# Masked attention pooling with layer norm: GpSimd's spreads issued in pairs around its products, and two of a tile's 25 rows scored by TensorE

## The edit

For tiles 0 to 29, TensorE turns rows 6 and 7 with a matmul against the identity into PSUM, ScalarE copies the four turned rows of a pair of tiles to SBUF, TensorE multiplies them with w as a column, and ScalarE copies the scores out. VectorE keeps 15 rows and GpSimd 8. In the last pair tile 30 stays at 16 and 9 rows; tile 31 goes from 19 and 6 to 18 and 7. GpSimd's spreads come in odd steps only, one ahead of the products and one behind them (in the last step, between them). ScalarE takes the exponentials after 4 rows instead of after the first part, VectorE's chain starts after 5 rows instead of 6, and for the last tile mask and maximum become one instruction.

```diff
@@ -36,9 +37,16 @@
     LATE = 26
     LATE_LOADS = ((0, 12), (12, ROWS))
     LAST_LOADS = ((0, 9), (9, 17), (17, 22), (22, ROWS))
-    POOL_PARTS = ((7, 12), (12, 16))
-    LAST_POOL_PARTS = ((3, 6), (6, 9))
+    POOL_PARTS = ((8, 12), (12, 16))
+    LATE_POOL_PARTS = ((7, 12), (12, 16))
+    LAST_POOL_PARTS = ((3, 7), (7, 10))
+
+    EXPS_BEHIND = 4
     POOL_ROWS = 9
+
+
+    PE_ROWS = (6, 7)
+    TURNED = len(PE_ROWS)
 
     END_SPREADS = ((0, 5), (5, 14), (14, ROWS))
...
+    def in_last_pair(g, i):
+        return isinstance(g, int) and pair_of(g, i) == LAST_PAIR
+
     def pool_parts_of(g, i):
-        return LAST_POOL_PARTS if is_last(g, i) else POOL_PARTS
+        return LAST_POOL_PARTS if is_last(g, i) else LATE_POOL_PARTS if in_last_pair(g, i) else POOL_PARTS
+
+    def pe_rows_of(g, i):
+        return () if in_last_pair(g, i) else PE_ROWS
 
     def dve_rows_of(g, i):
         parts = pool_parts_of(g, i)
-        return [j for j in range(ROWS) if not parts[0][0] <= j < parts[-1][1]]
+        return [j for j in range(ROWS) if not parts[0][0] <= j < parts[-1][1] and j not in pe_rows_of(g, i)]
...
@@ -299,20 +322,18 @@
             pool.wait_ge(zeros_written, 1 + BUFS)
             pool.wait_ge(w_rep_ready, 1)
 
-            def multiply(g, i):
-                if since(g, i, 2):
+            def multiply(g, i, n):
+                parts = pool_parts_of(g, i)
+                lo, hi = parts[n]
+                if n == 0 and since(g, i, 2):
                     pool.wait_ge(act_scores, tile(g, i) - 1)
-                waited = -1
-                for lo, hi in pool_parts_of(g, i):
-                    k = load_with(g, i, hi - 1)
-                    if k > waited:
-                        wait_landed(pool, g, i, k)
-                        waited = k
-                    first = pool_parts_of(g, i)[0][0]
-                    pool.tensor_tensor(pool_prods[:, i % 2, lo - first:hi - first, :],
-                                       xs[i % SLOTS][:, lo:hi, :],
-                                       w_rep[:, :].unsqueeze(1).to_broadcast([P, hi - lo, D]),
-                                       ALU.mult).then_inc(prods_ready, 1)
+                k = load_with(g, i, hi - 1)
+                if n == 0 or k > load_with(g, i, lo - 1):
+                    wait_landed(pool, g, i, k)
+                first = parts[0][0]
+                pool.tensor_tensor(pool_prods[:, i % 2, lo - first:hi - first, :], xs[i % SLOTS][:, lo:hi, :],
+                                   w_rep[:, :].unsqueeze(1).to_broadcast([P, hi - lo, D]),
+                                   ALU.mult).then_inc(prods_ready, 1)
 
             def spread(g, i):
                 b, half = i % BUFS, i % 2
@@ -326,14 +347,16 @@
                     ALU.mult).then_inc(weights_ready, 1)
 
 
-
             def step(g, i):
-                multiply(g, i)
-                if since(g, i, 3) and not is_last(g, i):
+                behind = i % 2 == 1 and since(g, i, 3)
+                if behind:
                     spread(g, i - 3)
-                if isinstance(g, int) and tile(g, i) == LAST - 1:
+                multiply(g, i, 0)
+                if behind and is_last(g, i):
                     spread(g, i - 2)
-                    spread(g, i - 1)
+                multiply(g, i, 1)
+                if behind and not is_last(g, i):
+                    spread(g, i - 2)
 
             each_tile(pool, step)
             spread(LAST_ROUND, SLOTS - 2)
...
+            act.copy(w_col[:, :], z_ps[:, 3 * D + 1:3 * D + 2]).then_inc(w_col_ready, 1)
 
             def sum_row(g, i, j):
                 prods = pool_prods[:, i % 2, j - pool_parts_of(g, i)[0][0], :]
@@ -413,6 +437,17 @@
                 act.wait_ge(z_summed, GROUPS * (g + 1))
                 act.activation(eps_z2[:, bass.ds(g, 1)], z_ps[:, 0:1], ACT.Square,
                                scale=eps ** 0.5).then_inc(eps_z2_ready, 1)
+
+
+            def move_turned(g, i):
+                act.wait_ge(rows_turned, tile(g, i) + 1)
+                act.copy(x_turned[:, :, :].rearrange("d r p -> d (r p)"), turned_ps[:, :]).then_inc(turned_moved, 1)
+
+            def copy_scores(g, i):
+                b = (i - 1) % BUFS
+                act.wait_ge(turned_scored, pair_of(g, i) + 1)
+                act.copy(scores[:, b:b + 2, PE_ROWS[0]:PE_ROWS[0] + TURNED],
+                         turned_ps[:, 0:2 * TURNED].rearrange("p (t r) -> p t r", t=2)).then_inc(pe_scores, 1)
 
             def step(g, i):
                 if is_last(g, i):
@@ -423,6 +458,9 @@
                     act.wait_ge(prods_ready, 2 * tile(g, i) + n + 1)
                     for j in range(lo, hi):
                         sum_row(g, i, j)
+                        if n == 0 and j == lo + EXPS_BEHIND - 1 and since(g, i, 2) and i % 2 == 0:
+                            exponentials(g, i - 2, pair_of(g, i) - 1)
+                            exponentials(g, i - 1, pair_of(g, i) - 1)
                     if n == 0 and is_first(g, i):
                         act.wait_ge(rest_ps_ready, 1)
                         act.copy(rest_rep[:, :], z_ps[:, D:3 * D + 1]).then_inc(rest_rep_ready, 1)
@@ -430,11 +468,12 @@
                         negate_mean(g + i // SLOTS - 1)
                     if n == 0 and is_last(g, i):
                         exponentials(g, i - 1, LAST_PAIR)
-                    elif n == 0 and since(g, i, 2) and i % 2 == 0:
-                        exponentials(g, i - 2, pair_of(g, i) - 1)
-                        exponentials(g, i - 1, pair_of(g, i) - 1)
-                    elif n == 0 and since(g, i, 5) and i % 2 == 1:
-                        copy_partial(g, i - 5)
+                    elif n == 0 and i % 2 == 1:
+                        move_turned(g, i)
+                        if since(g, i, 5):
+                            copy_partial(g, i - 5)
+                if i % 2 == 1 and not in_last_pair(g, i):
+                    copy_scores(g, i)
                 if is_first(g, i):
                     add_penalty()
                 if since(g, i, SLOTS) and i % SLOTS == 5:
@@ -468,9 +507,10 @@
             pe.wait_ge(ones_made, 1)
             pe.wait_ge(w_landed, 16)
             pe.matmul(z_ps[:, 0:D], ones[:, :], rows_in[:, 0:D], start=True, stop=True)
+            pe.matmul(z_ps[:, 3 * D + 1:3 * D + 2], rows_in[:, 0:D], ones[:, 0:1], start=True, stop=True)
             pe.matmul(w_ps, ones[:, :], rows_in[:, 0:D], start=True, stop=True).then_inc(w_ps_ready, 1)
             pe.wait_ge(rest_landed, 3 * 16)
-            pe.wait_ge(w_rep_ready, 1)
+            pe.wait_ge(w_col_ready, 1)
             pe.matmul(z_ps[:, D:3 * D + 1], ones[:, :], rows_in[:, D:3 * D + 1],
                       start=True, stop=True).then_inc(rest_ps_ready, 1)
             pe.wait_ge(consts_made, 4)
...
@@ -524,8 +564,28 @@
                 if i % 2 == 0 and since(g, i, 2):
                     fold_groups(g, i - 2)
 
+            def turn_rows(g, i):
+                if i % 2 == 0 and since(g, i, 2):
+                    pe.wait_ge(pe_scores, pair_of(g, i))
+                wait_landed(pe, g, i, load_with(g, i, PE_ROWS[-1]))
+                for r, j in enumerate(PE_ROWS):
+                    at = i % 2 * TURNED + r
+                    done = pe.matmul(turned_ps[:, at * P:(at + 1) * P], xs[i % SLOTS][:, j, :], ident[:, :],
+                                     start=True, stop=True)
+                done.then_inc(rows_turned, 1)
+
+            def score_turned(g, i):
+                pe.wait_ge(turned_moved, pair_of(g, i) + 1)
+                for at in range(2 * TURNED):
+                    done = pe.matmul(turned_ps[:, at:at + 1], x_turned[:, at, :], w_col[:, :], start=True, stop=True)
+                done.then_inc(turned_scored, 1)
+
 
             def step(g, i):
+                if not in_last_pair(g, i):
+                    turn_rows(g, i)
+                    if i % 2 == 1:
+                        score_turned(g, i)
                 if since(g, i, 3):
                     sum_up(g, i - 3)
@@ -604,6 +664,7 @@
                 first = number(k, m) - back
                 dve.wait_ge(dve_scores, first + n)
                 dve.wait_ge(act_scores, first + n)
+                dve.wait_ge(pe_scores, c + 1)
                 dve.tensor_tensor(masked[:, b:b + n, :], scores[:, b:b + n, :], penalty[:, bass.ds(first, n), :],
                                   ALU.add).then_inc(masked_ready, 1)
@@ -632,7 +693,17 @@
                               neg_batch_max[:, v, :].unsqueeze(2).to_broadcast([P, QUAD // SEGS, SEGS])
                               ).then_inc(neg_max_ready, 1)
 
+
+            def mask_and_max(c, k, m, back, n):
+                first = base(k, m) - back
+                b, h, v = first % BUFS, first % 2, first // 2 % 2
+                dve.wait_ge(dve_scores, number(k, m) - back + 1)
+                dve.wait_ge(act_scores, number(k, m) - back + 1)
```

(19 more changed lines are left out.)

## The computation

```python
def reference(x, lengths, w_att, b_att, ln_gamma, ln_beta):   # x: (512, 200, 128) f32
    scores = jnp.einsum('bld,d->bl', x, w_att) + b_att[0]
    mask = jnp.arange(200)[None, :] < lengths[:, None]
    attn = jax.nn.softmax(jnp.where(mask, scores, -jnp.inf), axis=-1)
    pooled = jnp.einsum('bld,bl->bd', x, attn)
    mu = jnp.mean(pooled, axis=-1, keepdims=True)
    var = jnp.var(pooled, axis=-1, keepdims=True)
    return (pooled - mu) * jax.lax.rsqrt(var + 1e-5) * ln_gamma + ln_beta
```

## Baseline

| | before |
|---|---|
| median of 3 runs | 142.1 us (141.61 to 142.27) |
| the profiled execution's own time | 141.74 us |
| its span | 140.0 us |
| VectorE (DVE) busy | 122.9 us, 88% |
| GpSimd (POOL) busy | 120.4 us, 86% |
| ScalarE (ACT) busy | 106.4 us, 76% |
| TensorE (PE) busy | 67.3 us, 48% |
| read from HBM | 52.43 MB |

### One profiled run, no edit

How to read it: one execution, slowest core, us unless ns; L and a number is a source line. 1 busy time by engine, 2 the same in 40 slices (tenths; PEclk the granted TensorE clock), 3 DMA queues, 4 the chain that set the end, 5 groups by cost and what they waited for, 6 DMA issues and landing times.

```text
span 140.0 us, 6289 instructions
## 1 busy us (share of the span) xinstructions
PE 67.3 (48%) x1704; PEld 57.4 (41%) x1704; DVE 122.9 (88%) x1131; ACT 106.4 (76%) x676; POOL 120.4 (86%) x116
## 2 busy tenths in 40 slices
PE   3050003863854443485444445585434444457970
PEld 2020003652844443364444444364334444447850
DVE  1569798988989899989989899989899999999833
ACT  1377677884878798898878787998878898996660
POOL 7257659978999999999999999999999999999852
PEclk9999999999599999559999999569999999999997
DMA  4999999999999999999999999999999999992002
GB/s 100 439 424 432 434 416 424 430 422 417 428 433 416 419 433 417 422 430 424 421 424 443 413 428 432 424 421 428 439 400 422 414 416 419 418 400 102 5 5 75
DMA packets 6662, 52.87 MB, mean 378 GB/s; under 512 B 757, under 2 KB 1400, under 8 KB 3448
## 3 DMA queue, kind: packets, MB, share of 16 engines
q1 hardware_dynamic: 6192, 52.50, 89.9%
q10 hardware_dynamic: 456, 0.20, 0.5%
HBM read 52.43 MB, written 0.26 MB: 376 GB/s over the span
## 4 chain that ended last, share of the span: by engine, by line
DMA 52%; POOL 18%; issue 11%; PE 8%; ACT 5%; SPq 2%; DVE 1%; POOLq 0%; ACTq 0%; DVEq 0%
DMA x_slots<-r_padded_embeddings_dram 52%; POOL pool_prods L312 12%; PE partial_ps L495 7%; POOL weights L322 6%; ACT pool_prods L374 3%; SPq L257 2%; ACT probs L383 1%; PE raw_ps L515 1%; ACT partial L409 0%; DVE result L705 0%; DVE stats L696 0%; ACT std L457 0%; POOLq L304 0%; DVE turned L620 0%; DVE neg_max L631 0%
## 5 line engine op out<-in xcount | busy, mean ns | idle before, releaser
L596 DVE SCALAR_TENSOR_TENSOR dve_prods<-x_slots,vec_ps 128x128 f32<-128x128 f32 x515 | 113.4, 279 | 8.0 <-DMA x_slots<-r_padded_embeddings_dram 7.6
L374 ACT ACTIVATE pool_prods<-pool_prods 128x128 f32<-128x128 f32 x285 | 84.1, 296 | 23.7 <-POOL pool_prods L312 23.7
L312 POOL TENSOR_TENSOR pool_prods<-x_slots,w_rep 128x640 f32<-128x640 f32 (+1 forms) x64 | 88.4, 1403 | 13.8 <-DMA x_slots<-r_padded_embeddings_dram 13.7
L495 PE MATMUL partial_ps<-x_slots,weights 128*32 128x128 f32 x1600 | 62.4, 298 | 61.0 <-POOL weights L322 60.9
L495 PEld LDWEIGHTS partial_ps<-x_slots,weights 128*32 128x32 f32 x1600 | 52.2, 119 | 69.0 <-POOL weights L322 67.8
L374 ACT ACTIVATION_READ_ACCUMULATOR pool_prods<-pool_prods 128x1 f32 x285 | 53.2, 187 | 0.0
L596 DVE DVE_READ_ACCUMULATOR dve_prods<-x_slots,vec_ps 128x1 f32 x515 | 42.1, 82 | 0.0
L322 POOL TENSOR_TENSOR weights<-probs,sel 128x400 f32<-128x400 f32 x31 | 26.8, 869 | 0.5 <-ACT probs L383 0.5
L383 ACT ACTIVATE probs<-masked,neg_max 128x25 f32<-128x25 f32 x32 | 9.6, 302 | 1.4 <-DVE neg_max L631 1.4
L515 PE MATMUL raw_ps<-partial,fold 128*32 128x128 f32 x32 | 6.7, 292 | 0.4 <-ACT partial L409 0.4
L383 ACT ACTIVATION_READ_ACCUMULATOR probs<-masked,neg_max 128x1 f32 x32 | 6.0, 187 | 0.0
(11 more groups left out here) (52 smaller groups left out, 28.9 us busy)
## 6 DMA issues: line engine op xcount, KB each, us to landing
x_slots<-r_padded_embeddings_dram SPq DMA_DIRECT2D x25, 1600.0 KB, 13.5
x_slots<-r_padded_embeddings_dram SPq DMA_DIRECT2D x5, 832.0 KB, 13.5
x_slots<-r_padded_embeddings_dram SPq DMA_DIRECT2D x5, 768.0 KB, 11.9
x_slots<-r_padded_embeddings_dram SPq DMA_DIRECT2D x3, 512.0 KB, 5.7
x_slots<-r_padded_embeddings_dram SPq DMA_DIRECT2D x2, 576.0 KB, 8.4
x_slots<-r_padded_embeddings_dram SPq DMA_DIRECT2D x1, 320.0 KB, 13.1
x_slots<-r_padded_embeddings_dram SPq DMA_DIRECT2D x1, 192.0 KB, 13.2
out_dram<-result ACTq DMA_DIRECT2D x1, 192.0 KB, 2.1
```

The source lines that it names most:

```text
L312: pool.tensor_tensor(pool_prods[:, i % 2, lo - first:hi - first, :], xs[i % SLOTS][:, lo:hi, :], w_rep[:, :].unsqueeze(1).to_broadcast([P, ...
L374: done = act.activation(prods, prods, ACT.Copy, accum_out=scores[:, i % BUFS, j:j + 1])
L495: done = pe.matmul(into[PB * q:PB * (q + 1), 0:D], weights[:, b, j, :], xs[i % SLOTS][:, j, :], start=(m < GROUPS), stop=(m >= 2 * ROWS - ...
L596: done = dve.scalar_tensor_tensor(dve_prods[:, h, n, :], row_of(k, m, j), 1.0, w_ps, ALU.mult, ALU.mult, accum_out=scores[:, b, j:j + 1])
```

## Timing with the edit

The edit cost 4.7% of the run time.

| | before | after |
|---|---|---|
| median | 142.03 us (141.61 to 142.27) | 148.93 us (148.30 to 149.03 but for one run) |
| ratio to before | | 1.0474, 95% interval 1.0439 to 1.0509 |
| profiled execution's own time | 141.74 us | 148.82 us |
| its span | 140.0 us | 147.1 us |

The change made the kernel 4.7% slower, 6.9 us. (A fourth run, in the slower state with a mean granted clock of 0.858 against 0.90 in the others, took 154.16 us and has no part in the ratio.)

The account below looks back on a forecast made before the run. The prediction took the HBM load to bound the middle and expected gains only behind it: 1.4 us from an earlier last mask plus 0.2 us from the joined instruction, 1.6 us in sum, giving 140.4 us (range 139.2 to 141.8).

Parts of the forecast that it names:

- load-bound middle: Through the middle HBM delivers some 424 GB/s, 3.85 us a tile; less work on an engine can't shorten that.
- shorter end: The change can only pay behind the load, in the stretch up to the last mask at 131.70 us.
- That TensorE's two turned rows a tile cost little beside its 48%: In the middle: TensorE has room for the turned rows, ScalarE's copies replace rows it no longer adds up; no new bound.
- The way to the other side: VectorE's chain waits for scores behind two ScalarE copies, slots come free late; 0.2 us a pair, 143.5 us; slower: 0.08.
- The gain at the end: Behind the load: an earlier last mask plus mask and maximum in one instruction, 1.6 us in sum.
- the joined instruction: In the tail, mask and maximum in one instruction give back about 0.2 us.
- The 1.4 us: Last mask at 130.3 instead of 131.7 us, as VectorE, GpSimd's products and ScalarE's rows end earlier.
- The saved rows in the middle: One row fewer a tile saves VectorE 0.2 us and GpSimd about 0.25 us, without shortening the load-bound middle.

## Afterwards

### Why the prediction was wrong

The forecast was 140.4 us, 1.2% faster, from a load-bound middle and a shorter end. The kernel took 148.93 us, 4.7% slower.

**The main cause.** The change closes a loop of waits from one pair of tiles to the next, and the loop has no slack. (GpSimd's spread turns the exponentials of a tile's scores into a matrix of weights; its products are the rows times w; VectorE's mask is the first of five small operations that lead from the scores to the exponentials.) GpSimd's spread now stands ahead of the odd tile's products and waits for the exponentials. These wait for VectorE's chain, whose mask waits for TensorE's scores. Those wait for a ScalarE copy that stands behind ScalarE's sums over the very products that GpSimd is to make. At the full clock one turn takes 7.66 us, with 7.7 us a pair from the load. Where TensorE's granted clock falls to 0.5, its queue ahead of ScalarE's copy grows and a turn takes up to 9.33 us, and the lateness is never won back. Six of the 14 turns, with mean granted clocks of 0.75 to 0.86, took 8.02 to 9.33 us; the first two, where the kernel before was slow as well (8.13 and 8.42 us from mask to mask), took 8.14 and 8.73; the other six took 7.65 to 7.92. Moving this one spread from ahead of the two products to between them, with all other work as it was, brought the kernel from 148.93 to 141.43 us. With both spreads behind the products it took 141.85. Both kernels had a step from mask to mask of over 9 us as well, and the next one took 6.8 us, so that the lateness was won back.

**That TensorE's two turned rows a tile cost little beside its 48%, so that there is no new bound in the middle.** This step failed: the middle got a new bound, the loop, with 8.22 us a pair on average against the load's 7.7. As a matter of throughput it held: with the same matmuls and nobody waiting for them the kernel took 141.13 us, and without them 141.04. But I judged by busy shares and followed no chain of waits around a pair. VectorE's share fell from 88% to 80% and GpSimd's from 86% to 76%, TensorE's rose from 48% to 76%, and ScalarE was busy for 2 us more. An engine's share can't show a loop.

The Trainium skill says in "PSUM — Partial Sum Buffer", section "Engine vs sequencer instructions", that "ScalarE/VectorE/GpSimdE queues are strict FIFO". By that rule a wait ahead of the products holds up the products too. The trace agrees: GpSimd waited 2.71 us for the exponentials until 76.63 and began the odd tile's products at 77.46 only, behind the spread.

**The way to the other side.** I named it, as two ScalarE copies that VectorE's chain waits for, at 0.2 us a pair and 143.5 us, and gave slower 8 chances in 100. The mask did wait, 13.6 us in 11 waits. What was missing was GpSimd's reordered spread, which turns a late mask into late products and so into the next late mask, and the lower clock. From the first spread that stands ahead of an odd tile's products (18.77 us) to the fifteenth (133.90) the turns took 115.13 / 14 = 8.22 us, 0.52 us over the load, not 0.2. Slots that come free late were not the carrier either: the load kept nearly full speed until the end.

**Average busy share at one clock.** TensorE's share of 48% hid that its granted clock falls to 0.5 in some stretches, in the kernel before too (mean 0.932). With the turned rows it was then busy for 6.80 of 6.80 us (63.5 to 70.3). In such a stretch the weighted sums, the turnings and the scoring stood one behind another ahead of ScalarE's next copy. Leaving out 10 of 25 rows of the weighted sums gave 145.04 us, so the length of TensorE's queue accounts for a good part of the loss, given a loop that can't recover. How much exactly stays open, since that kernel was also granted a lower clock (0.844 against 0.900).

**The gain at the end.** I had VectorE done with tile 31 near 130, GpSimd's products near 129.3, the mask 1.4 us earlier than 131.70, and 0.2 us from the joined instruction. The 1.4 us were mis-sized. With the two rows scored by nobody, so that neither the loop nor TensorE is in the way, the mask of the last tile came at 131.20, 0.5 us earlier. The joined instruction did bring its 0.2 us (0.22 us from the mask to the transpose, before 0.43), and the kernel gained 0.7 us (141.04 us against 141.77). The mask came right behind VectorE's own last row, which ended at 131.13 and not near 130. VectorE was not held by the load at the end: it waited for one last at 120.73, began tile 31 at 126.60 and not about 126, and needed 4.5 us for its 18 rows, the small operations and a wait of 0.24 us, where I had 4. In the kernel before it had begun that tile at 126.88; the 127.09 that I took for it is the tile's second row. (A row's price was read too low, too: 113.4 us over 515 rows are 0.22 us, though the rows start 0.21 us apart.) ScalarE's last row ended at 131.06, hardly sooner, behind GpSimd's last products at 130.04. Those I had too early because the product of tile 30 waited for the load, the first of the two spreads that still stand ahead of the last products waited for exponentials, and the last tile has seven rows of products instead of six, which my sum left out (1.29 + 1.01 us against 1.99). The saved rows in the middle bought nothing, as the load already set the pace there. That part of the forecast, a middle bound by HBM at about 424 GB/s, held for every kernel whose loop had slack.

**The pairing.** I gave it no price. Alone, without TensorE's rows, it cost 0.7% (142.85 us), with GpSimd waiting 7.9 us in 15 waits for exponentials, for which it had waited 0.5 us before. Its turns near the end took 7.65 and 7.63 us at mean granted clocks of 1.00 and 0.61. So the pairing takes the slack, and the way over TensorE's scores makes the turn grow at the lower clock; neither alone costs the 6.9 us.

### What to carry to other kernels

Before moving work between engines in a pipelined kernel, draw the loop that leads from one engine's instruction in a round to the same one in the next, through the other engines' queues and in each one's own order, and add up the durations. It needs clear slack under the pace of the load: here turns that could fall to 6.8 us recovered from stalls, and turns of 7.66 against 7.7 kept every one of them. A cheap cure to try first is to put the waiting instruction one place later, behind work that does not need it.

### What the runs showed of the hardware

TensorE's granted clock stood at 0.50 (1.2 GHz) from 63.5 to 69.5 us although it was busy in all of this time; in the 3.5 us before, it had been busy for 1.38 only. The Trainium skill, "TensorE: Matmul & The Clock Gate", section "What's actually happening", says that "the default state is throttled, and activity releases the throttle". By that rule a fall behind an idle stretch is expected, and the trace agrees on this fall; the full clock (2.4 GHz) came back between 69.5 and 70.0. But not every such stretch was followed by a fall: TensorE was idle for 2.12 us ahead of 63.01 and for 2.13 us ahead of 80.57, and from 78 to 84 us the granted clock stayed at 1.00.

The mean granted clock did not follow TensorE's busy share from kernel to kernel. With 10 of 25 rows of the sums left out TensorE was busy for 71% of the span at a mean of 0.844, after the change for 76% at 0.900, with both spreads behind the products for 75% at 0.951, and in the kernel before for 48% at 0.932.

The start of the trace shows a granted clock of 1.00, yet the 50 matmul records of a tile at 24.57 us took 3.14 us, as long as those at 64.82 us under a granted clock of 0.50 (3.12). The durations are the better witness there.
